# Grouped FFN of a decoder block: down products wait for each copy of the transposes by itself, the group weights' transpose moves to another ring of PSUM banks

**Profile.** One profiled execution on the slowest core, in us unless ns is written; L12 is line 12 of the kernel. 1 busy time (PEld: TensorE's weight loads), 2 busy tenths in 40 slices (PEclk: granted clock), 3 DMA queues, 4 the chain that ended last, 5 costly groups with the idle time before them and its releaser, 6 DMA issues.

```text
span 2067.6 us, 41875 instructions
## 1 busy us (share of the span) xinstructions
PE 1897.6 (92%) x15824; PEld 1514.5 (73%) x15824; DVE 1368.7 (66%) x3584; ACT 988.1 (48%) x1944; POOL 619.9 (30%) x991
## 2 busy tenths in 40 slices
PE   6999999999998889999877799999999999999998
PEld 5878888888887678888765566666666666666665
DVE  2578788888777354443577777777777778777632
ACT  1345545555554443443434445545455455454542
POOL 0243443443444630010223333233233323322100
PEclk9899999999999899999999999999999999999999
DMA  5401010070001443234121000000000000000200
GB/s 157 158 4 29 15 42 18 21 229 25 14 23 42 139 163 99 89 101 146 62 67 59 22 21 9 14 22 21 22 21 22 21 4 19 22 26 27 69 6 8
DMA packets 80645, 107.59 MB, mean 52 GB/s; under 512 B 17600, under 2 KB 64832, under 8 KB 79552
## 3 DMA queue, kind: packets, MB, share of 16 engines
q1 hardware_dynamic: 74304, 88.12, 13.3%
q0 software_dynamic: 6144, 16.79, 2.4%
HBM read 63.99 MB, written 40.89 MB: 51 GB/s over the span
## 4 chain that ended last, share of the span: by engine, by line
PE 78%; DVE 9%; ACT 6%; issue 4%; DMA 1%; SPq 1%; another core or an unknown queue 0%; ACTq 0%; DVEq 0%; POOL 0%
PE ps L2010 16%; PE ps L370 6%; PE ps L746 5%; PE ps L803 5%; PE ps L1386 5%; PE ps L2030 5%; PE ps L1409 3%; PE ps L429 3%; PE ps L2002 2%; PE ps L763 2%; PE ps L1730 2%; PE ps L1506 2%; PE ps L1716 2%; PE ps L791 1%; PE ps L1741 1%
## 5 line engine op out<-in xcount | busy, mean ns | idle before, releaser
L2010 PE MATMUL ps<-EARLY,arena 128*128 128x352 f32 x512 | 165.2, 469 | 0.0
L2010 PE MATMUL ps<-EARLY,BIG 128*128 128x352 f32 x512 | 164.9, 468 | 0.0
L1386 PE MATMUL ps<-arena 128*128 128x128 f32 x1136 | 139.2, 277 | 16.9 <-ACT arena L1464 9.9
L370 PE MATMUL ps<-arena,EARLY 128*128 128x256 f32 x640 | 151.7, 386 | 0.0
L1386 PEld LDWEIGHTS ps<-arena 128*128 128x128 f32 x1136 | 134.2, 192 | 23.6 <-ACT arena L1464 12.2
L2010 PEld LDWEIGHTS ps<-EARLY,arena 128*128 128x128 f32 x512 | 93.4, 190 | 63.7 <-issue 20.6
L2010 PEld LDWEIGHTS ps<-EARLY,BIG 128*128 128x128 f32 x512 | 93.5, 190 | 63.2 <-issue 19.8
L1464 ACT ACTIVATE arena<-ps,BIG 128x128 f32<-128x128 f32 x304 | 86.6, 369 | 94.3 <-PE ps L1386 88.0
L370 PEld LDWEIGHTS ps<-arena,EARLY 128*128 128x128 f32 x640 | 119.9, 193 | 15.4 <-DVE arena L482 0.4
L1635 POOL DMA_INDIRECT arena<-results_by_slot,posi x64 | 63.2, 988 | 215.8 <-DVE X L1588 147.3
L1244 POOL DMA_INDIRECT rows_by_slot<-staged,posi x64 | 64.0, 1000 | 197.4 <-DMA staged<-rows_by_token 162.7
(11 more groups left out here) (415 smaller groups left out, 4608.3 us busy)
## 6 DMA issues: line engine op xcount, KB each, us to landing
arena<-rows_by_slot SPq DMA_DIRECT2D x38, 256.0 KB, 2.7
results_by_slot<-arena SPq DMA_DIRECT2D x38, 256.0 KB, 2.1
rows_by_slot<-zrow SPq DMA_DIRECT2D x3, 2304.0 KB, 15.5
BIG<-in_moe_w SPq DMA_DIRECT2D x3, 1792.0 KB, 8.9
X<-in_x SPq DMA_DIRECT2D x8, 512.0 KB, 6.2
rows_by_token<-BIG SPq DMA_DIRECT2D x16, 256.0 KB
columns_by_block<-BIG SPq DMA_DIRECT2D x16, 256.0 KB
staged<-rows_by_token SPq DMA_DIRECT2D x16, 256.0 KB
```

Source lines behind the costliest of these rows:

```text
L370: m = e.matmul(ps[:, f * 256:f * 256 + 256], w_in[:, c, c0 + f * P:c0 + f * P + P], L.hT[:, c, :], start=c == 0, stop=c == 1, skip_group_c ...
L1386: m = e.matmul(ps[:, q * 256 + f * P:q * 256 + f * P + P], L.W[q][:, w:w + P], src[:, q, c * P:c * P + P], start=c == 0, stop=c == 1, skip ...
L2010: m = e.matmul(ps[:, 0:352], L.hT[:, c, ts], WG[:, c, g * 352:g * 352 + 352], start=False, stop=c == 1, skip_group_check=True)
```

**Starting point.**

- time, median of 3 runs: 2063.88 us (2057.87 to 2071.07)
- the profiled execution: 2069.37 us, span 2067.6 us
- PE busy: 1897.6 us, 92% of the span
- DVE busy: 1368.7 us, 66%
- ACT busy: 988.1 us, 48%
- POOL busy: 619.9 us, 30%
- share of PE in the chain that ended last: 78% (DVE 9%, ACT 6%)
- stage s6: its first gate products at 1155 us, its last down products at 2060 us

**Computes.**

```python
scores = jax.nn.softmax(x @ gate_w.T, axis=-1)
topk_w, topk_idx = jax.lax.top_k(scores, TOP_K)
w_e = jnp.zeros((N, E), x.dtype).at[jnp.arange(N)[:, None], topk_idx].add(topk_w)
flat = w_e[:, inv_map]
scalar = flat.sum(-1)
soft = jax.nn.softmax(jnp.where(flat == 0, NEG_INF, flat), axis=-1)
xg = x[:, None, :] + jnp.einsum('ngi,ghi->ngh', soft, mask_up_w)
g = jnp.einsum('ngh,gih->ngi', xg, gate_proj_w)
u = jnp.einsum('ngh,gih->ngi', xg, up_proj_w)
a = jax.nn.silu(g) * u
d = jnp.einsum('ngi,ghi->ngh', a, down_proj_w)
y = jnp.einsum('ng,ngh->nh', scalar, d)
```

**Change tried.** Three waits move and one bank changes its ring.

```
@@ pe_s6
-            ps = bank.take("s5", k("so"), s6v, n, "soT")
+            ps = bank.take("s6", k("so"), s6v, n, "soT")
...
                     ps = bank.take("s6", k(f"at{i}{c}"), s6a, n, f"at{i}{c}")
-                    e.wait_ge(*s6v.at(n, f"ag{i}7"))
+                    e.wait_ge(*s6v.at(n, f"ag{i}{(2, 5, 7)[c]}"))
...
                 ps = bank.take("s6", k(f"d{i}"), s6v, n, f"x{i}")
-                e.wait_ge(*s6a.at(n, f"at{i}2"))
...
                 for q in range(11):
+                    if q % 4 == 0:
+                        e.wait_ge(*s6a.at(n, f"at{i}{q // 4}"))
                     m = e.matmul(ps[:, 0:256], L.AT[:, q, :], WD[:, q, :], start=q == 0, stop=q == 10, skip_group_check=True)
```

**Predicted.** TensorE, busy 92% of the span, bounds s6. Gains of 7.9 + 3.9 + 1.8 + 6.5 = 20.1 us, 0.97%, turn 2069.37 into 2049.3 for the profiled execution and the 2063.88 median into 2044; range 2030 to 2057.

**Outcome.** Change in run time: -0.61%.

| | before | after |
|---|---|---|
| median (9 runs each) | 2057.87 us (2050.25 to 2071.07) | 2049.97 us (2041.77 to 2053.26) |
| ratio, 95% interval | | 0.9939 (0.9921 to 0.9957) |
| the profiled execution, span | 2069.37, 2067.6 us | 2049.97, 2048.2 us |
| first L1988 to the end of the span | 917.4 us | 905.3 us |

The account below looks back on a forecast made before the run.

Parts of the forecast that it names:

- first block: In stage s6's first block, L1730 moves into the pause and L2002 takes its place: 1.8 us gained.
- chain stretch: From L1716's end to the next gate products: L2002 waits for L2110, 0.61 us gained a block, 7.9 in 13.
- h place: Tile 0's down products lose their wait, then L1953 waits for rows h from L893: 3.9 us over 14 blocks.
- last blocks: At the end, with s4 and later s5 over, waits before L1730, L2021 and L2030 go: 6.5 us together.
- satisfied waits at borders: Two more waits within each of 32 groups of down products cost about nothing, 0 to 3 us in all.
- falls of the clock: Rival, chance 0.07: the merged pause behind L1730 lowers TensorE's clock; falls in all 13 blocks cost 22 us, giving 2066.
- the forecast's own case: The main case, chance 0.70: 20.1 us gained, 2044 us, own range 2034 to 2052.
- The rule of what is late next: At each removed wait in s6, the next late arrival limits the gain: 20.1 of 52 us come back.
- The condition that L2002 must not start later than 0.2 us behind L2110: Sign in the chain stretch: the forecast is wrong if L2002 starts later than 0.2 us behind L2110.
- the 0.3 to 0.4 that were named as a sign: Sign at the h place: L1953 waiting 0.3 to 0.4 us for L893 would show the forecast right.
- DVE takes the 0.61 back: Rival, chance 0.16: the second four gate banks wait for a late L2105, losing 7.9 us, giving 2051.7.

Follow-up runs that it names:

- the second pair: Before and after, unchanged, profiled again on the same chip: 929.4 and 911.7 us from the first L1988 to the end.
- the last set: Set timing before and after, unchanged, again: mean granted clock 0.979 over after's 7 runs and 0.982 over before's 12; before's median there 2061.1 us.
- The kernel with the waits alone: Before with only the waits of transposes and down products changed, the group weights' transpose staying in ring s5: ratio 1.0009 (0.9993 to 1.0024).
- the copy ahead: After with VectorE's copy to `soT` and the addition of the block before's second tile put ahead of the two scans: ratio 0.9943 (0.9918 to 0.9967).
- the copy on ScalarE: After with the copy to `soT` made by ScalarE and the addition ahead of the scans: 2036.89 us, ratio 0.9815 (0.9785 to 0.9846).
- the bank alone: Before with only the group weights' transpose moved from ring s5 to s6, all waits as before: ratio 0.9966 (0.9941 to 0.9991).

**Why the prediction was right, and where it was off.**

Forecast 2044 us and within the range, 1.0% less than before, in truth 0.6%. The forecast's gain was 20.1 us; measured are 12.6 by the ratio and 12.1 in stage s6 of the profiles. That 2044 and 2049.97 stand so close is in part luck: before's median was 2063.88 in the three runs that the forecast starts from and 2057.87 in all nine, and 0.97% less than that is 2038. Step by step (the steps add up to 12.3 of the 12.1):

| step | forecast | profile |
|---|---|---|
| first block, L1988 to L2002 | 1.8 | 1.8 |
| chain stretch, 13 blocks | 7.9 (0.61 each) | 6.5 (0.50 each), less 0.8 lost behind L2002 |
| h place, 13 blocks | 3.7 | about 2.3 |
| last blocks, with the fourteenth h place | 6.5 + 0.2 | 7.3 |
| satisfied waits at borders | 0 (to 3) | 0 |
| falls of the clock, net, in these two profiles | 0 in the forecast's own case | -4.8 |

- **The rule of what is late next held.** L1730 went into the pause, L2002 waits for L2110 (now L2111), L1953 waits for h, and the last blocks have no waits ahead of L2021 and L2031. That 52 us of idle time give back well under half was the main point: 20 were forecast and 12 came, and the two halves of the change run alone show it too.
- **The chain stretch was mis-sized by 0.11 us a block.** L2002 starts 0.25 us behind the addition, not 0.15; the 0.15 was measured on L1730. From L1506 to the end of the copy nothing moved, as the prediction said. The condition that L2002 must not start later than 0.2 us behind L2110 is missed by these 0.05 us. Another 0.06 us a block is lost between L2002 and L1750.
- **The h place was mis-sized in the same way.** From L1750 to L1953 a block is 0.21 us shorter, and 0.05 of it is lost behind L1953. In all fifteen places L1953 starts 0.05 us behind the end of the rows h, as the prediction said; its waits are 0.58 us on the mean, not the 0.3 to 0.4 that were named as a sign.
- **The clock was the rival that came in part.** The step that failed is what stood against it: that the longest wait before down products, 1.6 us, was followed by no fall, and that in sum a block idles less than before. It decided nothing, since 4 falls are not 12, but in this profile it took 4 x 1.6 = 6.5 us, and one of before's (1.7 us) fell away: 4.8 us of the 8 that the middle blocks had gained. In the second pair the falls were 4 against 5, so the term is not fixed; the clocks of all runs in the last set put it at about 5 us, give or take 4. I should have given the forecast's own case a few falls, since before's trace had a fall as well. The kernel with the waits alone, where the merged pause is longer, shows the rival nearly full size: 10 falls, ratio 1.0009.
- **DVE takes the 0.61 back: no, but close.** The second four had no wait, with the masked copy done 0.14 us before them. Putting the copy ahead of the scans showed the chain bind at once.
- **Satisfied waits cost nothing.** The 22 records took 4.9 to 5.0 us, and as much with a wait at every product.

The unchanged part of the kernel gave 7.3 us of the difference between the two profiled executions, more than half of what the change gives. Had I held the forecast of 2049.3 us against after's 2049.97 in its profile, it would have looked right to 0.03%, and wrongly so.

**What to carry to other kernels.**

A wait that is taken away gives back only the distance to the next late arrival, and that is read from the timeline around each place: here 52 us of waits held 17 us of gain at full clock. Where an engine waits at the head of a chain that runs on without a gap, look at the last link that it will wait for, not at the first: moving a copy forward in the chain gave nothing, taking it off the chain's engine gave 0.8 us a block, and the kernel that has it, with the change and without falls, is 1.8% faster than before. Waits that are merged into one longer pause can cost more than they did apart, because TensorE's clock may fall behind it; if the pause can't be removed, fill it with products that nobody needs, which took 10 falls to none.

**What the runs showed of the hardware.**

**The clock falls at pauses as short as 1.6 us in work that is otherwise dense.** In every profile the falls of the middle blocks have one place in the block, and it moves with the pauses: before, in tile 0's down products, behind two waits of TensorE close together (1.30 and 0.58 us ahead of the earlier trace rows); after, from 0.4 us before the end of the merged pause (1.62 us, with 0.49 before it) to 1.4 us behind it, around the end of L1730's 2.25 us with the waits alone, behind the second four (1.64 us) with the copy ahead. Each time TensorE went from 2.4 to 1.2 GHz for 3 to 4 us and lost 1.6 to 1.7 us, or for twice as long and lost 3.1 (three blocks of after in its last set, one in each of two kernels close to it). With the pause at the head filled, and with only 0.5 and 0.96 us of it left (the copy on ScalarE), no middle block had one. The same pause is followed by a fall in some blocks and not in others; what decides between them was not found.

In before's two profiles and that of the bank alone the first of the two waits tells them apart in part. L1750's wait is either short, as in the next section, or 1.30 to 1.39 us; all eight falls stand in the 17 blocks where it is long, none in the 22 others. One such block of before's second profile:

```profile
1293.61 0.66 PE L1750 MATMUL ps<-c_ident,arena 128*128 128x128 f32 x4 [1.34 <-ACT arena L1828]
...
1295.17 6.70 PE L2030 MATMUL ps<-BIG,arena 128*128 128x256 f32 x22 [0.58 <-ACT arena L2142]
```

At each of these places the work right beside the pause is transposes or products with K = 32. Whether a pause of the same length between full products has falls wasn't tried.

**The clean block has two lengths, 0.65 to 0.8 us apart, in every kernel.** L1750 waits either some 0.55 or some 1.33 us for ScalarE's L1828, which needs the products L1741 (in three of the later blocks 0.3 us at most or not at all). In after, TensorE's and ScalarE's rows of one block of each kind, and of the fifteenth block:

```profile
1339.91 1.07 PE L1741 MATMUL ps<-arena 128*32 128x256 f32 x16
...
1342.67 0.60 ACT L1828 ACTIVATE arena<-ps 128x512 f32<-128x512 f32 x1 [2.77 <-remote]
...
1399.09 1.07 PE L1741 MATMUL ps<-arena 128*32 128x256 f32 x16
...
1401.08 0.60 ACT L1828 ACTIVATE arena<-ps 128x512 f32<-128x512 f32 x1 [1.99 <-PE ps L1741]
...
1979.02 1.07 PE L1741 MATMUL ps<-arena 128*32 128x256 f32 x16
1980.16 0.60 ACT L1828 ACTIVATE arena<-ps 128x512 f32<-128x512 f32 x1 [1.15 <-PE ps L1741]
```

L1741 ends at 1340.98, 1400.16 and 1980.09 by its records, and ScalarE, idle each time, starts 1.69, 0.92 and 0.07 us later. SyncE's DMA for the next keys and values, which waits for the same products, starts with it (1342.67, 1401.07). In the first two cases POOL is at its gathers from DRAM (L1635), in the third they are over. So the signal comes late while the gathers run, in one of two sizes; whether they cause it wasn't tried. L1750's wait of 0.5 to 1.3 us in most middle blocks is as much as the change gives, and its mix of short and long differs from set to set, which may be a part of why before's medians differ by 0.8%.
